# Down weights of all experts kept on chip in a routed mixture-of-experts stage

**Profiler page.** How to read it: one execution, slowest core, us unless ns; L and a number is a source line. 1 busy time by engine, 2 the same in 40 slices (tenths; PEclk the granted TensorE clock), 3 DMA queues, 4 the chain that set the end, 5 groups by cost and what they waited for, 6 DMA issues and landing times. The chain is left out here.

```text
span 1181.4 us, 22592 instructions
## 1 busy us (share of the span) xinstructions
PE 1062.4 (90%) x8188; PEld 660.0 (56%) x8188; DVE 779.2 (66%) x2357; ACT 572.4 (48%) x1192; POOL 384.8 (33%) x499
## 2 busy tenths in 40 slices
PE   5789899977999899999999889899999999876898
PEld 3447645556775454455665544457777555543455
DVE  6843578558568654577888578573454676969755
ACT  3858435663425534364555256515443144537443
POOL 2445303000001210033666425437776033842000
PEclk9979999998989999999999899999999999987999
DMA  9100000000023030000000000427665400000001
GB/s 373 58 1 3 1 1 2 1 1 0 1 88 147 2 143 1 0 1 2 3 3 2 1 2 1 186 88 218 184 194 163 143 1 2 2 1 0 1 1 36
DMA packets 23485, 60.73 MB, mean 51 GB/s; under 512 B 3681, under 2 KB 12009, under 8 KB 22480
## 3 DMA queue, kind: packets, MB, share of 16 engines
q1 hardware_dynamic: 18864, 48.92, 11.8%
q0 software_dynamic: 4512, 10.37, 3.0%
HBM read 52.95 MB, written 8.29 MB: 52 GB/s over the span
## 5 line engine op out<-in xcount | busy, mean ns | idle before, releaser
L972 ACT ACTIVATE PT<-PS 128x384 f32<-128x384 f32 (+1 forms) x320 | 153.2, 531 | 160.2 <-PE PS L720 115.8
L871 DVE CUSTOM_DVE_ANT_0 junk<-PS,TRI 128x128 bf16<-128x128 f32 (+1 forms) x384 | 111.0, 353 | 2.3 <-PE PS L701 2.3
L701 PE MATMUL PS<-KS,QM 32*128 32x128 f32 (+1 forms) x768 | 90.2, 345 | 8.7 <-ACT PT L972 1.6
L701 PEld LDWEIGHTS PS<-KS,QM 32*128 32x128 f32 x768 | 73.7, 184 | 41.2 <-issue 21.9
L270 PE MATMUL PS<-identb 128*128 128x512 bf16 x366 | 92.8, 391 | 3.7 <-PEq L480 1.1
L720 PE MATMUL PS<-QM,KS 32*128 32x256 f32 (+1 forms) x768 | 88.5, 347 | 0.5 <-ACT PT L972 0.2
L1052 POOL TENSOR_TENSOR OD<-OD 128x256 f32<-128x256 f32 x16 | 11.6, 726 | 235.9 <-DVE OD L931 235.9
L1030 POOL TENSOR_SCALAR_AFFINE_SELECT PT<-PT 128x512 f32<-128x512 f32 x96 | 60.3, 635 | 69.8 <-ACT PT L972 69.8
L790 PE MATMUL PS<-PT,VM 128*32 128x256 f32 (+1 forms) x1024 | 72.7, 359 | 8.5 <-POOL PT L1030 7.8
L1301 POOL TENSOR_TENSOR ROT<-RC,RS 128x512 f32<-128x512 f32 x16 | 20.3, 1269 | 148.1 <-DVE RS L1290 145.4
L720 PEld LDWEIGHTS PS<-QM,KS 32*128 32x128 f32 x768 | 65.8, 184 | 3.3 <-issue 2.7
(11 more groups left out here) (392 smaller groups left out, 2653.6 us busy)
## 6 DMA issues: line engine op xcount, KB each, us to landing
WD<-w2d_in SPq DMA_DIRECT2D x47, 256.0 KB, 3.4
WU<-w2u_in SPq DMA_DIRECT2D x1, 5632.0 KB, 18.2
WA<-wl_in SPq DMA_DIRECT2D x1, 5137.0 KB, 16.2
GB<-gate_rows SPq DMA_DIRECT2D x8, 512.0 KB, 8.0
WU<-chosen SPq DMA_DIRECT2D x16, 256.0 KB, 6.0
WB<-wb_in SPq DMA_DIRECT2D x1, 3208.0 KB, 19.3
WA<-wa_in SPq DMA_DIRECT2D x1, 2560.0 KB, 15.5
WA<-w2s_in SPq DMA_DIRECT2D x6, 384.0 KB, 17.0
```

Source lines behind the costliest of these rows:

```text
L701: return pe.matmul(PS[:, s, m * T:m * T + n], queries(U, v)[rows, m * P:(m + 1) * P], keys(U, v)[rows, 0:n], start=True, stop=True, skip_g ...
L871: last = dve.tensor_tensor_reduce(junk[:, s, m * P:m * T + P], PS[:, s, m * T:m * T + (m + 1) * P], TRI[:, (1 - m) * P:T], 1.0, NEG, ALU.a ...
L972: act.activation(PT[:, g % 3, st_slot(k), 0:W], PS[:, st_bank(g, k), 0:W], ACT.Exp, scale=scale).then_inc(S["at_exp"], 1)
```

**Timings so far.**

- time, median of 3 (lowest, highest): 1184.6 us (1181.36, 1185.83)
- the profiled execution's own time: 1183.52 us
- its span: 1181.4 us
- PE busy: 1062.4 us (90%)
- DVE busy: 779.2 us (66%)
- ACT busy: 572.4 us (48%)
- POOL busy: 384.8 us (33%)
- mean granted TensorE clock: 0.965
- HBM read, written: 52.95 MB, 8.29 MB

**Computes.**

```python
logits = h @ router_w.T
probs = jax.nn.softmax(logits, axis=-1)
top_vals, top_idx = jax.lax.top_k(probs, K)          # E, K = 16, 4
top_vals = top_vals / jnp.maximum(top_vals.sum(-1, keepdims=True), 1e-09)
comb = jnp.zeros((N, E)).at[jnp.arange(N)[:, None], top_idx].add(top_vals)
g = jnp.einsum('nh,ehi->eni', h, w_gate)
u = jnp.einsum('nh,ehi->eni', h, w_up)
y = jnp.einsum('eni,eih->enh', jax.nn.silu(g) * u, w_down)   # 176 -> 256
routed = jnp.einsum('enh,ne->nh', y, comb)
shared = jax.nn.silu(h @ sh_gate) * (h @ sh_up) @ sh_down
return (routed + jax.nn.sigmoid(h @ sh_gate_w) * shared).reshape(orig)
```

**Modification.** The down weights of all 16 experts are loaded whole: the first 128 channels (128 partitions x 16 x 256) into HCX, the joined space of H and CX, with one DMA that goes out once the blocks are assigned and the tables in that space have been read (`blocks`, `located`); the other 48 into WD, with one DMA at the start of the stage. In each block TensorE reads the expert's number into a register and takes the weights at that offset. The loads between the blocks and their waits are gone. XB moves into the space of WA that holds q2, k2 and v2, and the host lays `w2d` out by partition.

```diff
@@ -151,9 +151,9 @@
         return es.enter_context(nc.semaphore(name))
 
     X = sb("X", [P, TT, D])
-    H = sb("H", [P, TT, D])
     HT = sb("HT", [P, KD, B * T])
-    CX = sb("CX", [P, TT, D])
+    HCX = sb("HCX", [P, 2 * TT, D])
+    H, CX = HCX[:, 0:TT, :], HCX[:, TT:2 * TT, :]
     CXT = sb("CXT", [P, KD, B * T])
     WA = sb("WA", [P, A_N])
     VEC = sb("VEC", [P, V_N])
@@ -2176,8 +2176,8 @@
             OWNF, ROWF = (tmp(x, [P, NBLK]) for x in ("OWNF", "ROWF"))
             EXPERT, DEST, FROM = (tmp(x, [P, NBLK], U32) for x in ("EXPERT", "DEST", "FROM"))
             WU = tmp("WU", [P, E2, W2U])
-            WD = tmp("WD", [P, RINGW, 2 * D])
-            XB = tmp("XB", [P, RINGX, D])
+            WD = tmp("WD", [P, E2, D])
+            XB = WA[:, L_AT["q2"][0]:L_AT["q2"][0] + RINGX * D].rearrange("p (r n) -> p r n", r=RINGX)
             YB = tmp("YB", [P, RINGE, D])
             XT, HID, HIDT = (tmp(x, [P, 2, 2 * P]) for x in ("XT", "HID", "HIDT"))
             AE = tmp("AE", [P, 2, I2])
@@ -2211,12 +2211,8 @@
             with nc.Block() as block:
                 @block.sync
                 def _(sp):
-                    def weights(b):
-                        e = sp.value_load(EXPERT[0:1, b:b + 1], min_val=0, max_val=E2 - 1)
-                        sp.dma_start(WD[:, b % RINGW, :], w2d[bass.ds(e, 1)].rearrange("a p n -> p (a n)")
-                                     ).then_inc(S[f"weights{b % RINGW}"], 16)
-
                     sp.dma_start(WU[:].rearrange("p e n -> p (e n)"), w2u).then_inc(S["ups_in"], 16)
+                    sp.dma_start(WD[0:REST], w2d[0:REST, E2:2 * E2, :]).then_inc(S["weights0"], 16)
                     for g in range(TT // 2):
                         norm["tokens"](sp, g)
                         sp.dma_start(token_rows[2 * g * P:2 * (g + 1) * P, :].rearrange("(t p) n -> p t n", p=P), H[:, 2 * g:2 * g + 2, :]
@@ -2225,11 +2221,8 @@
                         sp.wait_ge(S["down_ps"], d["down_ps"] + units(i - RING2, NCH - 1))
                         sp.dma_start(W2[:, i % RING2, :], w2s[i]).then_inc(S[f"w_slot{i % RING2}"], 16)
                     sp.wait_ge(S["blocks"], d["blocks"] + 1)
-                    for b in range(RINGW):
-                        weights(b)
-                    for b in range(NBLK - RINGW):
-                        sp.wait_ge(S["down_ps"], d["down_ps"] + routed(b))
-                        weights(b + RINGW)
+                    sp.wait_ge(S["located"], d["located"] + 1)
+                    sp.dma_start(HCX[:], w2d[:, 0:E2, :]).then_inc(S["weights0"], 16)
                     for j in range(RINGE):
                         sp.wait_ge(S[f"out_slot{j}"], d[f"out_slot{j}"] + 16 * len(range(j, NBLK, RINGE)))
                     for g in range(TT // 2):
@@ -2328,14 +2321,16 @@
                         last.then_inc(S["hidden_turned"], 1)
 
                     def expert_down(b):
-                        pe.wait_ge(S[f"weights{b % RINGW}"], d[f"weights{b % RINGW}"] + 16 * (b // RINGW + 1))
+                        e = pe.value_load(EXPERT[0:1, b:b + 1], min_val=0, max_val=E2 - 1)
+                        if b == 0:
+                            pe.wait_ge(S["weights0"], d["weights0"] + 32)
                         pe.wait_ge(S["hidden_copied"], d["hidden_copied"] + b + 1)
                         if b >= 2:
                             pe.wait_ge(S["evacuated"], d["evacuated"] + b - 1)
-                        for k in range(2):
-                            last = pe.matmul(down_bank(b), HIDT[:, b % 2, k * P:(k + 1) * P], WD[:, b % RINGW, k * D:(k + 1) * D],
-                                             start=k == 0, stop=k == 1)
-                        last.then_inc(S["down_ps"], 1)
+                        pe.matmul(down_bank(b), HIDT[:, b % 2, 0:P], HCX[:, bass.ds(e, 1), :].rearrange("p a n -> p (a n)"),
+                                  start=True, stop=False)
+                        pe.matmul(down_bank(b), HIDT[0:REST, b % 2, P:2 * P], WD[0:REST, bass.ds(e, 1), :].rearrange("p a n -> p (a n)"),
+                                  start=False, stop=True).then_inc(S["down_ps"], 1)
 
                     norm["columns"](pe, 1)
                     route(range(0, TT // 2))
@@ -3092,9 +3087,9 @@
     both[:, 0, :, P // 2:] = both[:, 1, :, 0:P // 2]
     pairs = np.concatenate([n["L2_ffn_w_gate"], n["L2_ffn_w_up"]], axis=2)
     w2u = np.ascontiguousarray(pairs.reshape(E2, KD, P, 2 * I2).transpose(2, 0, 1, 3).reshape(P, E2 * W2U))
-    w2d = np.zeros((E2, P, 2 * D), np.float32)
-    w2d[:, :, 0:D] = n["L2_ffn_w_down"][:, 0:P]
-    w2d[:, 0:REST, D:] = n["L2_ffn_w_down"][:, P:]
+    w2d = np.zeros((P, 2 * E2, D), np.float32)
+    w2d[:, 0:E2] = n["L2_ffn_w_down"][:, 0:P].transpose(1, 0, 2)
+    w2d[0:REST, E2:] = n["L2_ffn_w_down"][:, P:].transpose(1, 0, 2)
     a = lambda k: column_of(n["L1_attn_" + k])
     vec = cat([column_of(n["L0_ffn_up_bias"])] + [a(k) for k in ("ln1_g", "ln1_b", "ln2_g", "ln2_b", "tm_u", "tm_mu_r",
               "tm_mu_k", "tm_mu_v", "cm_mu_r", "cm_mu_k")]
```

**Outcome.** Slower: a run takes 1.8% more time than it did.

| | before | after |
|---|---|---|
| time, median of 8 (lowest, highest) | 1181.95 us (1180.7, 1185.83) | 1203.8 us (1201.23, 1208.25) |
| ratio, 95% interval | | 1.0183 [1.0163, 1.0202] |
| span of the profiled execution | 1181.4 us | 1199.8 us |
| mean granted TensorE clock | 0.965 | 0.967 |
| HBM read | 52.95 MB | 43.51 MB |

The change makes the kernel slower by about 21.6 us (0.0183 x 1182), outside the predicted range.

A forecast was written before the change was run, and what follows sets the result against it. TensorE was taken as the limit in the 47 routed blocks. About +3 us from the late first load and delayed gathers, less 1 us from earlier scatters, was given as +2 to +3 us; predicted 1187 us, range 1181 to 1199 us.

The forecast's parts named there:

- Loads between the blocks are hidden, so nothing is gained there: In the 47 routed blocks, TensorE never waits for the 256 KB weight loads; removing them gains at most about 1 us.
- The first transfer of 2.1 MB costs 2.8 us by landing late: At the blocks' start, the load shares engines with gathers, takes 9.8 plus about 1.5 us, lands at 805.6 us, 2.8 late.
- a side term of 0 to 2 us: Near the blocks' start, the 2.1 MB load's long descriptors may hold up the next blocks' gathers, another 0 to 2 us.
- the interval of the gathers in that sum: Gathers beside the 2.1 MB load: 131 KB every 1.30 us, about 100 GB/s, leaving the load 215 GB/s.
- The second register read in a block is hidden: In each block TensorE's added register read costs nothing, as the up matmuls' read shows 0.0 us of idle in steady state.
- The 0.79 MB load behind the up weights meets slack: At the stage's start, the 786 KB load delays only the token rows' stores, which have slack; no cost.
- the sum for one block: Per routed block on TensorE: one more register read, taken as hidden, so nothing added.
- The strongest rival that was named: Second register read not hidden: 0.25 us a block, 12 us, about 1199 us; no own chance, slower by over 0.5% 0.28.

**Why the prediction missed.**

**The main cause.** The kernel became slower by 1.83% [1.63, 2.02], because the second down matmul now takes 48 rows instead of 128. In the old kernel its other 80 rows were zeros; the new one leaves them out. Each of the 47 blocks then goes from 128-row matmuls to 48-row ones and back, and at both changes TensorE's weight load stands still 0.33 us, where it otherwise runs under the matmul before. A block takes 2.83 us instead of 2.49, and the stretch from the first to the last down matmul 128.5 us instead of 112.2. With 128 rows put back, the stretch was 112.8 us and the ratio 1.0041 [1.0019, 1.0063]; with only the 48 rows put into the old kernel they were 128.3 us and 1.0128 [1.0093, 1.0163].

The Trainium skill states in "TensorEngine Tiling (Array Packing)", section "Key Properties", that a switch of tiling mode drains TensorE, and lists modes of 128, 64 and 32 rows under "Available Configurations". By that list 48 rows fit the 64-row mode and 96 rows need that of 128. The traces agree: stops at both changes with 48 rows, none with 96. They don't show the mode itself, only the forms 48*128 and 96*128, so what inside TensorE makes the stop stays open.

**Loads between the blocks are hidden, so nothing is gained there: right.** TensorE set the pace in both kernels. HBM reads fell by 9.4 MB, and with the other causes taken away (128 rows put back, the second group's load moved behind the token rows' stores, and the 2.1 MB load cut to an eighth) the ratio was 1.000 [0.998, 1.002].

**The first transfer of 2.1 MB costs 2.8 us by landing late: wrong in the mechanism, near in size.** It took 8.8 us, where 9.8 plus 1.5 were reckoned, and landed 1.4 us before it was needed; only in the single run with 96 rows did the first down matmul wait for it, by 0.48 us. What it did was hold up a gather beside it, which the prediction had as a side term of 0 to 2 us. The time from the gather list to the first down matmul grew by 1.83 us in the changed kernel (14.73 from 12.90); with the load cut to an eighth it was 12.90 again. That this is near the forecast 2.8 us is luck. So is the interval of the gathers in that sum: 1.30 us left out the scatters between them, and 31 gathers in the 80 us of the row are one in 2.6 us; but at the start, where the load runs, they do go 1.25 us apart.

**The second register read in a block is hidden: right.** With one read instead of two the block stayed at 2.49 us, and the time was the same within its interval.

**The 0.79 MB load behind the up weights meets slack: wrong.** The token rows' stores stood behind it, and VectorE waited 0.91 us for them. The kernel before shows no wait there, but that says only that the slack is not below zero, not how large it is. This load went ahead of transfers that were needed. With 2.1 MB in the same place the wait was 2.08 us (1.77 us where each block also had one register read less), and with 1.6 MB, in a single run, 4.33 us, so it doesn't follow the size alone. In the first of these traces TensorE stood idle 3.44 us for want of VectorE's table, and its clock was 0.50 in the matmuls behind it (788 to 790 us).

**The step that failed** is the sum for one block. It counted, for TensorE, a second register read and nothing else. The second down matmul's change from 128 rows to 48 stood in it at nothing, and no reason was given; it measured 0.34 us in each block, 16.3 us over the 47. The strongest rival that was named, a cost of about 0.25 us in each block and 1199 us, had nearly the right size by the wrong cause: it put it on the register read. The miss was first one of reading the diff: `[0:REST]` on both operands was in it. The old kernel has no such matmul in this stage, but its trace shows the price elsewhere. In its attention stages TensorE goes from 128 rows to 32, and back from 32 to 128, and the weight load stands still 0.33 us in each of these two places (the 32-row matmuls are given a tile position in the array, the 48-row ones are not):

```profile
113.03 3.32 PEld L531 LDWEIGHTS PS<-WA,QT 128*128 128x128 f32 x16 [0.20 <-issue]
116.68 0.76 PEld L493 LDWEIGHTS PS<-QT,KT 32*128 32x128 f32 x16 [0.33 <-issue]
...
686.59 0.19 PEld L720 LDWEIGHTS PS<-QMX,KSX 32*128 32x128 f32 x2
687.11 0.20 PEld L766 LDWEIGHTS PS<-CST,MX 128*128 128x128 f32 x2 [0.33 <-issue]
```

The second pattern stands there 14 times. At other changes of rows, among matmuls of other shapes, the idle time listed runs from none to 0.7 us, so the trace would have called for the term and not settled its size: two stops of 0.33 us in 47 blocks are 31 us, an estimate from these rows. The rows also speak against the reading that 48 rows stop the loads because 48 isn't a multiple of 32: 32 rows do the same.

**What to carry to other kernels.**

A matmul with few rows isn't free between matmuls with 128: here two changes cost 0.34 us in a block of 2.49 us. With the rows filled up by zeros to 96 or 128 the block stayed at 2.49 us, and the filling was worth about 16 us. When a tuned kernel pads with zeros, ask what the padding buys before taking it out. And when TensorE sets the pace, look at the idle time of the weight loads (PEld), not at that of the matmuls: the latter read 0.0 in both kernels from 820 to 900 us. A load that is moved or joined should go behind those that something waits for.

**What the runs showed of the hardware.**

- A change between 128-row and 48-row float32 matmuls stops the weight load for 0.33 us each way, of which about 0.34 us in all per pair of changes end up in the block's time; between 128 and 96 rows there is no stop. Between 128 and 32 rows the trace of before shows 0.33 us in both directions in some places, and other sizes or none in others.
- A transfer of 2.1 MB (128 rows of 16 KB) held up gathers of 128 rows x 1 KB issued beside it on another queue, by 1.8 us to the first down matmul in one trace and 3.2 us (16.1 - 12.9) in another; one of 0.26 MB did not.
- 3.44 us of idle on TensorE were followed by a granted clock of 0.50 (1.2 GHz) from 788 to 790 us; the 32 matmuls that find the places of the blocks' rows (`locate`) took 2.36 us instead of 1.55. In the run with 96 rows 5.68 us of idle were followed by a clock of 0.50 up to 796 us, and they took 2.67 us.
